# Normalisation averages moved into the norm group, and the order of GpSimd's two subtractions exchanged, in a two-branch depthwise convolution kernel

## The chip, the cores and the metric

The kernel runs on one core of a Trainium2 chip. The metric is the device time of one launch in microseconds (us). Five engines work side by side and meet only at semaphores: TensorE (PE in the profile, its weight loads apart as PEld), VectorE (DVE), ScalarE (ACT), GpSimd (POOL) and SyncE (SP), whose queue starts all DMAs.

## The reference

The input x is 32 images of 512 channels of 56 by 56. Per image:

```
xn = groupnorm(x, 32 groups of 16 channels, eps 1e-5)
f  = relu(W_conv @ xn + b_conv)                     # 512 -> 128 channels
g  = relu(W_conv @ mean(xn) + b_conv)               # one value per channel
kern1 = ((g*wk + bk)*wck + bck)    as 5x5 per channel
kern2 = ((g*wk2 + bk2)*wck2 + bck2) as 3x3, dilation 2
y1 = W_fuse @ depthwise(f, kern1) + b_fuse
y2 = W_fuse @ depthwise(f, kern2) + b_fuse
out = x + concat(y1, y2)
```

The norm is folded into the first convolution: the weights of an image are W_conv times one over the standard deviation (`wn`), and the mean goes into a bias, which two more columns of the first matmul of an image give.

## The kernel before, in words

An image is cut into 7 groups of 8 rows (448 columns), and the loops run over images and, inside, over steps j = 0 to 6. All products of float32 are made of an upper and a lower half: `x_hi`, `x_lo`, `wn_hi`, `wn_lo`, and so on, three matmuls for one product. In step j the engines do the following for group g = 7n + j:

- TensorE: `bands` twice (the depthwise convolutions as banded matmuls on the transposed f, even bank and odd bank, 21 matmuls each), `conv_in` for group g + 2 (12 matmuls into `f_bank`), `fuse` for the two output halves (12 matmuls into `y_banks`), and `bands` for the fresh even bank (21 matmuls).
- ScalarE: `round_x` (upper halves of x of group g + 3, four tiles), `round_band` for the even and the odd bank (`o_hi`), then for group g + 2 `make_f` (relu out of `f_bank`), `make_gf` (f times g) and `round_f` (upper half of f, `fp`).
- GpSimd: `split_x` (four `x_lo`) for group g + 3, and `rest_of_f` (lower half of f, `fp`) for group g + 2.
- VectorE: `rest_of_band` twice (`o_lo`), statistics of x of a group ten steps ahead (`channel_stats`), and `add_y` twice, which adds into the ring that is stored.
- SyncE's queue: the transpose of f (`ft<-fp`) for group g + 2, the store of group g - 1, a load 13 groups ahead.

Each engine runs its list in the order in which it is written; a wait holds up all that is behind it on that engine.

Once per image the norm of the next image (n + 1) is made, as a chain over four engines. Its steps are: `norm_channels` (VectorE, step 3, `chan`), `average_channels` (TensorE, L804), `norm_deviations` (VectorE, L669 `grp` and L671 `dev`), `square_deviations` (ScalarE, L469), `average_deviations` (TensorE, L809), `norm_variance` (VectorE, L675 `var`), `root` (ScalarE, L465), `norm_weights` (VectorE, L681 to L688, `wn`), `round_weights` (ScalarE, L474, `wn_hi`), `rest_of_weights` (GpSimd, L400, `wn_lo`). Beside it `split_shift` (GpSimd, L389 to L395) makes the two columns of the mean. The profile writes the square's output `dev2` as `dev`, and the small PSUM tiles of the chain (the averages, the root, the Newton steps) as `small_bank`.

NORM_FROM is 4, so the chain stands in step 4, the norm group. The new weights are first used by `conv_in` of step 5, which makes group 0 of image n + 1 (450 columns instead of 448), and which waits for `wn_lo` (`wn_ready`) and the shift (`pair_ready`) ahead of its first matmul. Before the change, TensorE has `average_channels` at the end of step 3 and `average_deviations` inside the `conv_in` of step 4, after the first of its four tiles.

Of the kernel before, what the change touches and what calls it, by code (L numbers as in the profile page):

```python
# [39 lines left out]
ROUND_LEAD = 3  # L40
# [32 lines left out]
def build(nc, x, w_conv, b_conv, wk, bk, wck, bck, wk2, bk2, wck2, bck2, w_fuse, b_fuse, out):  # L73
# [3 lines left out]
    with ExitStack() as ctx:  # L77
# [162 lines left out]
        def group_no(n, j):  # L240
            return GROUPS * n + j
# [102 lines left out]
        def _(pool):  # L344
# [25 lines left out]
            def split_x(g, j, at, tiles=range(CT)):  # L370
                s = small_slot(j)
                for t in tiles:
                    pool.wait_ge(xh_ready, CT * g + t + 1)
                    pool.tensor_tensor(x_lo[:, s, t, 0:CHUNK], x_ring[:, t, bass.ds(at, CHUNK)],  # L374
                                       x_hi[:, s, t, 0:CHUNK].bitcast(F32), ALU.subtract).then_inc(xl_ready, 1)

            def rest_of_f(g):
                pool.wait_ge(fh_ready, g + 1)
                if not isinstance(g, int) or g > 0:
                    pool.wait_ge(t_done, 16 * g)  # L380
                pool.tensor_tensor(fp[:, 1, :], f_all, fp[:, 0, :], ALU.subtract).then_inc(fl_ready, 1)  # L381
# [16 lines left out]
            def rest_of_weights(n):  # L398
                pool.wait_ge(wnh_ready, n + 1)
                pool.tensor_tensor(wn_lo[:, :, :], wn[:, :, :], wn_hi[:, :, :].bitcast(F32),  # L400
                                   ALU.subtract).then_inc(wn_ready, 1)

            def image(n, final):
                here, there = pool.snap(slot(n)), pool.snap(slot(n + 1))
                for j in range(GROUPS):
                    g, k, at = group_no(n, j + ROUND_LEAD), j + ROUND_LEAD, ahead(j, ROUND_LEAD, here, there)
                    if final and k >= GROUPS:
                        pass
                    elif j == NORM_FROM:
                        split_x(g, k, at, (0, 1))  # L410
                        split_shift(n + 1)
                        split_x(g, k, at, (2, 3))
                        rest_of_weights(n + 1)
                    else:
                        split_x(g, k, at)
                    if not final or j + CONV_LEAD < GROUPS:
                        rest_of_f(group_no(n, j + CONV_LEAD))

            split_x(0, 0, 0)

# [41 lines left out]
        def _(act):  # L462
# [4 lines left out]
            def square_deviations(n):  # L467
                act.wait_ge(dev_ready, n + 1)
                nc.scalar.activation(dev2[:, :], dev[:, :], ACT.Square).then_inc(dev2_ready, 1)  # L469
# [15 lines left out]
            def round_x(j, at, tiles):  # L485
                for t in tiles:
                    nc.scalar.activation(x_hi[:, small_slot(j), t, 0:CHUNK], x_ring[:, t, bass.ds(at, CHUNK)],  # L487
                                         ACT.Copy).then_inc(xh_ready, 1)
# [25 lines left out]
            def step(n, j, here, there, final=False):  # L514
                g = group_no(n, j)
                lead, rounds = g + CONV_LEAD, not (final and j + ROUND_LEAD >= GROUPS)
                convs = not (final and j + CONV_LEAD >= GROUPS)
                at = ahead(j, ROUND_LEAD, here, there)
                if rounds:

                    if j + ROUND_LEAD >= GROUPS:
                        act.wait_ge(x_loaded[j + ROUND_LEAD - GROUPS], loads_of(n + 1))
                    round_x(j + ROUND_LEAD, at, (0, 1))
                act.wait_ge(even_done, g + 1)
                round_band(even_bank, EVEN)
                if j == NORM_FROM and not final:
                    square_deviations(n + 1)
                act.wait_ge(odd_done, g + 1)
                round_band(odd_bank, ODD)
                if rounds:  # L530
                    round_x(j + ROUND_LEAD, at, (2,))
                    if j == NORM_FROM and not final:
                        root(n + 1)
                    round_x(j + ROUND_LEAD, at, (3,))
                if convs:
                    if j + CONV_LEAD == GROUPS:
                        image_biases(lead, n + 1)
                    make_f(lead)
                    make_gf(lead)
                    if j == NORM_FROM and not final:  # L540
                        round_weights(n + 1)
                    round_f(lead)

            def image(n, final):
                here, there = act.snap(slot(n)), act.snap(slot(n + 1))
# [31 lines left out]
        def _(dve):  # L577
# [149 lines left out]
            def step(n, j, here, there, stats_on, norms):  # L727
                g = group_no(n, j)
                at, before = ((here, there + HW - SEAM) if j == 0 else (here + j * CHUNK - SEAM, None))
                k = (j + STATS_LEAD) % GROUPS  # L730
                image_ahead = n + (j + STATS_LEAD) // GROUPS
                stats_at = (there if j + STATS_LEAD < 2 * GROUPS else here) + k * CHUNK

                if norms and j == NORM_FROM:
                    norm_deviations(n + 1)
                rest_of_band(even_bank, EVEN, even_split(g))
                rest_of_band(odd_bank, ODD, odd_split(g))
                if norms and j == NORM_FROM:
                    norm_variance(n + 1)
                if stats_on:  # L740

                    dve.wait_ge(x_loaded[k], loads_of(image_ahead))
                    dve.sem_inc(dve_paced, 1)
                    channel_stats(stats_at, k, (0,))
                if norms and j == NORM_FROM:
                    norm_weights(n + 1)
                elif stats_on and k == GROUPS - 1:

                    channel_stats(stats_at, k, (1, 2, 3)).then_inc(stats_done, 1)
                    norm_channels(image_ahead)  # L750
                elif stats_on:
                    channel_stats(stats_at, k, (1, 2))
                add_y(g, 0, at, before)
                if stats_on and k != GROUPS - 1:
                    channel_stats(stats_at, k, (1, 2, 3) if norms and j == NORM_FROM else (3,))
                add_y(g, 1, at, before)

            def image(n, later):
# [25 lines left out]
        def _(pe):  # L784
# [27 lines left out]
            def conv_in(g, j, first_of=None, between=None):  # L812

                width, s = CHUNK, small_slot(j)
                if first_of is not None:
                    width = CHUNK + 2
                    pe.wait_ge(pair_ready, first_of + 1)
                if not isinstance(g, int) or g > 0:
                    pe.wait_ge(f_ready, g)
                for t in range(CT):  # L820
                    pe.wait_ge(xl_ready, CT * g + t + 1)
                    if first_of is not None and t == 0:
                        pe.wait_ge(wn_ready, first_of + 1)
                    ins = three(f_bank[:, 0:width], (wn_hi[:, t, :], wn_lo[:, t, :]),
                                (x_hi[:, s, t, 0:width], x_lo[:, s, t, 0:width]), t == 0, t == CT - 1)
                    if between is not None and t == 0:
                        average_deviations(between)
                ins.then_inc(f_done, 1)

            def bands(view, band_row, j, fresh=False):  # L830
                top = 0 if j == 0 else -HALO
# [24 lines left out]
            def step(n, j, final=False):  # L856
                g = group_no(n, j)
                norm = j == NORM_FROM and not final
                more = not (final and j + CONV_LEAD >= GROUPS)
                lead = g + CONV_LEAD  # L860
                pe.wait_ge(t_done, 16 * (g + 1))
                bands(even_v, -HALO, j).then_inc(even_done, 1)
                bands(odd_v, BAND_ROWS - HALO, j, fresh=True).then_inc(odd_done, 1)
                if more:
                    conv_in(lead, j + CONV_LEAD, n + 1 if j + CONV_LEAD == GROUPS else None, n + 1 if norm else None)
                fuse(g, 0)
                last = final and j == GROUPS - 1
                if not last:
                    fuse(g, 1)

                bands(even_v, 2 * BAND_ROWS - HALO, j, fresh=True).then_inc(windows_read, 1)
                if last:
                    pe.wait_ge(windows_read, CHUNKS)
                    pe.sem_inc(even_done, 1)
                    fuse(g, 1)
                if j == NORM_FROM - 1 and not final:
                    average_channels(n + 1)

            def image(n, final):
                for j in range(GROUPS):  # L880
# [42 lines left out]
```

## Time and profile before

| | |
|---|---|
| median of three runs | 1762.73 us (1762.60 to 1762.98) |
| the profiled execution | 1761.91 us, its span 1760.2 us |
| busy: PE, POOL, DVE, ACT | 97%, 81%, 78%, 72% of the span |
| one image in steady state | some 52.9 us |

The span is the time between the first and last instruction of the execution that the profiler recorded. A busy share says how much of it an engine had something to do; where an engine waits and for whom is in the view of waits, and when in the timeline. The last two columns of a matmul's row in the timeline are its form and count; matmuls overlap, so the distance between two starts tells what one costs, not its duration.

### The profile page before, as it was taken

Reading aid. Unit: us, or ns where it says so; the run is one execution under the profiler, and the core shown is the slowest. Engines: PE = TensorE matmul, PEld = TensorE weight load, DVE = VectorE, ACT = ScalarE, POOL = GpSimd, SP = SyncE. Lnnn points to the kernel's source line nnn. Section 1 sums busy time; section 2 is a strip of 40 time slices with the busy share of each in tenths; the row PEclk is TensorE's granted clock in tenths of the full one; section 3 lists DMA queues with packets and bytes.
Section 4 is the critical chain, followed back from the end, with each engine's and each line's share of the span. In section 5 each row is a group of like instructions: output and inputs, shape, how many; then the busy total and the mean of one; then the engine's idle time right before and its main releaser. Section 6 shows DMA issues by size and latency. Waiting matters only on the chain.

```text
span 1760.2 us, 56627 instructions
## 1 busy us (share of the span) xinstructions
PE 1701.0 (97%) x19630; PEld 1563.4 (89%) x19630; DVE 1381.1 (78%) x2392; ACT 1265.8 (72%) x2179; POOL 1419.3 (81%) x1325
## 2 busy tenths in 40 slices
PE   1899999999999999999999999999999999999997
PEld 1788999999999999999999999999999999999996
DVE  7678887788887788887788887788887787887864
ACT  1677777777777777777777777777777777777773
POOL 5688888888888888888888888888888888888883
PEclk9999999999999999999999999999999999999999
DMA  8499999999999999999999999999999999999976
GB/s 280 115 287 301 299 304 313 300 304 297 303 302 313 302 303 297 304 300 313 304 299 301 302 302 313 302 299 303 300 304 313 301 299 304 299 306 312 298 202 190
DMA packets 646003, 514.49 MB, mean 292 GB/s; under 512 B 416224, under 2 KB 645856, under 8 KB 645984
## 3 DMA queue, kind: packets, MB, share of 16 engines
q1 hardware_dynamic: 645984, 514.25, 99.5%
q8 instruction: 10, 0.16, 0.0%
q14 instruction: 9, 0.07, 0.0%
HBM read 205.92 MB, written 205.52 MB: 234 GB/s over the span
## 4 chain that ended last, share of the span: by engine, by line
PE 59%; DMA 17%; POOL 7%; ACT 5%; DVE 5%; SPq 3%; issue 3%; POOLq 0%; DVEq 0%; ACTq 0%
DMA ft<-fp 11%; PE f_bank L786 7%; POOL fp L381 7%; PE f_bank L788 7%; PE f_bank L787 7%; PE y_banks L786 6%; DMA x_ring<-in_x_dram 6%; PE y_banks L787 6%; PE y_banks L788 6%; PE even_bank L841 4%; PE even_bank L842 4%; PE even_bank L843 4%; ACT fp L508 3%; DVE stats L595 2%; PE odd_bank L841 2%
## 5 line engine op out<-in xcount | busy, mean ns | idle before, releaser
L374 POOL TENSOR_TENSOR x_lo<-x_ring,x_hi 128x448 fp32r<-128x448 f32 x896 | 929.8, 1069 | 9.8 <-ACT x_hi L487 9.6
L595 DVE BATCH_NORM_STATS2 stats<-x_ring 128x6 f32 (+1 forms) x896 | 509.5, 615 | 206.2 <-DMA x_ring<-in_x_dram 206.0
L381 POOL TENSOR_TENSOR fp<-f_pair,fp 128x896 f16<-128x896 f32 x224 | 424.8, 1896 | 270.7 <-ACT fp L508 270.7
L723 DVE SCALAR_TENSOR_TENSOR x_ring<-y_banks,bfuse,x_ring 128x896 f32 (+3 forms) x512 | 513.5, 1018 | 58.2 <-PE y_banks L788 57.7
L487 ACT ACTIVATE x_hi<-x_ring 128x448 fp32r (+1 forms) x896 | 465.5, 566 | 0.0
L841 PE MATMUL even_bank<-band_hi,ft 128*128 128x96 f16 (+3 forms) x3136 | 389.3, 202 | 5.2 <-DMA ft<-fp 5.2
L842 PE MATMUL even_bank<-band_lo,ft 128*128 128x96 f16 (+3 forms) x3136 | 388.4, 202 | 0.0
L843 PE MATMUL even_bank<-band_hi,ft 128*128 128x96 f16 (+3 forms) x3136 | 387.3, 201 | 0.0
L786 PE MATMUL f_bank<-x_hi,wn_hi 128*128 128x448 f32 (+1 forms) x896 | 349.7, 390 | 5.7 <-POOL wn_lo L400 4.4
L841 PEld LDWEIGHTS even_bank<-band_hi,ft 128*128 128x128 f16 x3136 | 298.7, 98 | 52.3 <-issue 46.6
L786 PE MATMUL y_banks<-o_hi,wfuse_hi 128*128 128x448 f32 x898 | 328.1, 365 | 4.6 <-DVE o_lo L713 2.9
L787 PE MATMUL f_bank<-x_lo,wn_hi 128*128 128x448 f32 (+1 forms) x896 | 329.7, 368 | 0.0
L788 PE MATMUL f_bank<-x_hi,wn_lo 128*128 128x448 f32 (+1 forms) x896 | 329.5, 368 | 0.0
L787 PE MATMUL y_banks<-o_lo,wfuse_hi 128*128 128x448 f32 x898 | 327.4, 365 | 0.0
L788 PE MATMUL y_banks<-o_hi,wfuse_lo 128*128 128x448 f32 x898 | 326.6, 364 | 0.0
L843 PEld LDWEIGHTS even_bank<-band_hi,ft 128*128 128x128 f16 x3136 | 299.7, 98 | 0.0
L842 PEld LDWEIGHTS even_bank<-band_lo,ft 128*128 128x128 f16 x3136 | 299.5, 98 | 0.0
L496 ACT ACTIVATE f_pair<-f_bank,bias_f,f_scale 128x448 f32<-128x448 f32 x224 | 162.5, 726 | 169.5 <-PE f_bank L788 168.3
L508 ACT ACTIVATE fp<-f_pair 128x896 f16<-128x896 f32 x224 | 212.5, 949 | 80.2 <-DMA ft<-fp 73.8
L843 PE MATMUL odd_bank<-band_hi,ft 128*128 128x96 f16 (+1 forms) x1568 | 212.5, 205 | 0.0
L842 PE MATMUL odd_bank<-band_lo,ft 128*128 128x96 f16 (+1 forms) x1568 | 212.5, 205 | 0.0
L841 PE MATMUL odd_bank<-band_hi,ft 128*128 128x96 f16 (+1 forms) x1568 | 212.4, 205 | 0.0
(107 smaller groups left out, 2524.3 us busy)
## 6 DMA issues: line engine op xcount, KB each, us to landing
x_ring<-in_x_dram SPq DMA_DIRECT2D x224, 896.0 KB, 6.3
out_dram<-x_ring SPq DMA_DIRECT2D x224, 896.0 KB, 5.0
ft<-fp SPq DMA_TRANSPOSE x224, 4.1
wconv_raw<-in_L_conv_W_conv_dram SPq DMA_DIRECT2D x1, 256.0 KB
wfuse_raw<-in_L_conv_W_fuse_dram SPq DMA_DIRECT2D x1, 128.0 KB
bfuse<-in_L_conv_b_fuse_dram SPq DMA_DIRECT2D x2, 0.5 KB
taps_row<-in_L_conv_wck_dram SPq DMA_DIRECT2D x2, 0.0 KB
taps_row<-in_L_conv_bck_dram SPq DMA_DIRECT2D x2, 0.0 KB
```

Of the source, the lines that this page charges most:

```text
L374: pool.tensor_tensor(x_lo[:, s, t, 0:CHUNK], x_ring[:, t, bass.ds(at, CHUNK)], x_hi[:, s, t, 0:CHUNK].bitcast(F32), ALU.subtract).then_inc ...
L381: pool.tensor_tensor(fp[:, 1, :], f_all, fp[:, 0, :], ALU.subtract).then_inc(fl_ready, 1)
L487: nc.scalar.activation(x_hi[:, small_slot(j), t, 0:CHUNK], x_ring[:, t, bass.ds(at, CHUNK)], ACT.Copy).then_inc(xh_ready, 1)
L508: nc.scalar.activation(fp[:, 0, :], f_all, ACT.Copy).then_inc(fh_ready, 1)
L595: ins = nc.vector.bn_stats(stats[:, t, bass.ds(BN * k, BN)], x_ring[:, t, bass.ds(at, CHUNK)])
L723: ins = nc.vector.scalar_tensor_tensor(xs, y_halves[:, h, :, lo:hi], bfuse[:, h:h + 1], xs, ALU.add, ALU.add)
L786: nc.tensor.matmul(dst, w[0], m[0], start=start, stop=False)
L787: nc.tensor.matmul(dst, w[0], m[1], start=False, stop=False)
L788: return nc.tensor.matmul(dst, w[1], m[0], start=False, stop=stop)
L841: nc.tensor.matmul(dst, fh, bh, start=fresh and q == 0, stop=False, skip_group_check=True)
L842: nc.tensor.matmul(dst, fh, bl, start=False, stop=False, skip_group_check=True)
L843: ins = nc.tensor.matmul(dst, fl, bh, start=False, stop=q == TILES - 1, skip_group_check=True)
```

## The change

In the norm group `average_channels` moves on TensorE from the end of step 3 to behind the odd `bands` of step 4, and `average_deviations` from behind the first tile of `conv_in` to behind its last. VectorE's `norm_deviations` goes behind the two `rest_of_band`, and `norm_variance` behind the first two tiles of statistics. ScalarE's `square_deviations` goes behind the four `round_x`, `root` behind `make_f`, and `round_weights` behind `round_f`. On GpSimd the shift follows all four `x_lo`, and `rest_of_f` comes ahead of `rest_of_weights`. SyncE's list stays as it is. Numbers of instructions stay as they are on all engines.

```diff
@@ GpSimd, image @@
                     elif j == NORM_FROM:
-                        split_x(g, k, at, (0, 1))
+                        split_x(g, k, at)
                         split_shift(n + 1)
-                        split_x(g, k, at, (2, 3))
-                        rest_of_weights(n + 1)
...
                         rest_of_f(group_no(n, j + CONV_LEAD))
+                    if not final and j == NORM_FROM:
+                        rest_of_weights(n + 1)
@@ ScalarE, step @@
-                    if j == NORM_FROM and not final:
-                        root(n + 1)
...
                     make_f(lead)
+                    if j == NORM_FROM and not final:
+                        root(n + 1)
                     make_gf(lead)
+                    round_f(lead)
                     if j == NORM_FROM and not final:
                         round_weights(n + 1)
-                    round_f(lead)
@@ VectorE, step @@
-                if norms and j == NORM_FROM:
-                    norm_deviations(n + 1)
                 rest_of_band(even_bank, EVEN, even_split(g))
                 rest_of_band(odd_bank, ODD, odd_split(g))
                 if norms and j == NORM_FROM:
-                    norm_variance(n + 1)
+                    norm_deviations(n + 1)
...
                 if norms and j == NORM_FROM:
+                    channel_stats(stats_at, k, (1,))
+                    norm_variance(n + 1)
                     norm_weights(n + 1)
@@ TensorE @@
-                    if between is not None and t == 0:
-                        average_deviations(between)
                 ins.then_inc(f_done, 1)
+                if between is not None:
+                    average_deviations(between)
...
                 bands(odd_v, BAND_ROWS - HALO, j, fresh=True).then_inc(odd_done, 1)
+                if norm:
+                    average_channels(n + 1)
...
-                if j == NORM_FROM - 1 and not final:
-                    average_channels(n + 1)
```

From here on, a line number of the changed kernel is the old one less one from L401 on, so that its L803 and L808 are L804 and L809 of before. On TensorE, in the norm group of the loop, the second average stands between the first and the second tile of `conv_in` before:

```order
L787 MATMUL f_bank<-x_lo,wn_hi 128x448
L788 MATMUL f_bank<-x_hi,wn_lo 128x448
L809 MATMUL small_bank<-dev,group_avg 128x4 [waits dev2_ready]
L821 REGISTER_ALU
L786 MATMUL f_bank<-x_hi,wn_hi 128x448 [waits xl_ready]
```

Now the first average stands between the odd bands and `conv_in`, and the second behind `conv_in`, ahead of `fuse`:

```order
L842 MATMUL odd_bank<-band_hi,ft 128x8x10
L802 REGISTER_ALU
L803 MATMUL small_bank<-chan,group_avg 128x8 [waits chan_ready]
L818 REGISTER_ALU
L820 ISA [waits f_ready]
L785 MATMUL f_bank<-x_hi,wn_hi 128x448 [waits xl_ready]
...
L787 MATMUL f_bank<-x_hi,wn_lo 128x448
L808 MATMUL small_bank<-dev,group_avg 128x4 [waits dev2_ready]
L847 ISA
L849 REGISTER_ALU [waits ol_ready]
L785 MATMUL y_banks<-o_hi,wfuse_hi 128x448 [waits y_added]
```

Eleven more matmuls of the main work now stand between the two averages than stood behind the bands before.

On GpSimd, at the end of the norm group's list, before (`fp` is the lower half of f, `wn_lo` that of the weights):

```order
L395 TENSOR_TENSOR x_lo<-shift_pair,x_hi 128x4x2
L373 REGISTER_ALU
L374 ISA
L374 TENSOR_TENSOR x_lo<-x_ring,x_hi 128x448
...
L400 TENSOR_TENSOR wn_lo<-wn,wn_hi 128x512
L380 REGISTER_ALU
L381 TENSOR_TENSOR fp<-f_pair,fp 128x896
```

and now:

```order
L393 CAST x_hi<-shift_pair 128x4x2
L394 REGISTER_ALU
L395 TENSOR_TENSOR x_lo<-shift_pair,x_hi 128x4x2
L380 REGISTER_ALU
L381 TENSOR_TENSOR fp<-f_pair,fp 128x896
L400 TENSOR_TENSOR wn_lo<-wn,wn_hi 128x512
```

The weights' lower half, on which TensorE waits, now stands behind the lower half of f. On ScalarE, in the same step, the difference (the square L469 and the root L465 further up in the old list are left out):

```order
+L468 REGISTER_ALU
+L469 ACTIVATE dev<-dev 128x4
 L491 REGISTER_ALU
 L496 ACTIVATE f_pair<-f_bank,bias_f,f_scale 128x7x64
+L465 ACTIVATE small_bank<-var 128x4
 L501 ACTIVATE f_pair<-f_pair,gain 128x7x64
-L474 ACTIVATE wn_hi<-wn 128x512
 L507 REGISTER_ALU
 L508 ACTIVATE fp<-f_pair 128x896
+L474 ACTIVATE wn_hi<-wn 128x512
 L487 ISA
 L487 ACTIVATE x_hi<-x_ring 128x448
```

The square and the root now stand in the chain that makes f, and the weights' upper half behind that of f.

## Rows read from the trace of the kernel before

**Rows 1.** The page, part 1: busy time and share of TensorE.

```profile
PE 1701.0 (97%) x19630; PEld 1563.4 (89%) x19630; DVE 1381.1 (78%) x2392; ACT 1265.8 (72%) x2179; POOL 1419.3 (81%) x1325
```

**Rows 2.** The waits: who waited for whom: total us, times, longest.

```profile
PEld small_bank L804 <- DVE chan L664: 29.4, 14, 24.0
...
PEld small_bank L809 <- ACT dev L469: 11.6, 30, 0.9
```

**Rows 3.** Timeline of TensorE, one norm group: start, us, engine, line, instruction.

```profile
725.23 0.39 PE L804 MATMUL small_bank<-chan,group_avg 128*128 128x8 f32 x2
725.47 0.20 PE L841 MATMUL even_bank<-band_hi,ft 128*128 128x80 f16 x1
...
727.16 0.45 PE L786 MATMUL f_bank<-x_hi,wn_hi 128*128 128x448 f32 x1
...
727.66 0.36 PE L788 MATMUL f_bank<-x_hi,wn_lo 128*128 128x448 f32 x1
728.11 0.39 PE L809 MATMUL small_bank<-dev,group_avg 128*128 128x4 f32 x2
728.35 0.45 PE L786 MATMUL f_bank<-x_hi,wn_hi 128*128 128x448 f32 x1
...
735.23 0.45 PE L786 MATMUL f_bank<-x_hi,wn_hi 128*128 128x450 f32 x1
```

**Rows 4.** Timeline of TensorE, a step without a norm.

```profile
740.19 0.21 PE L841 MATMUL even_bank<-band_hi,ft 128*128 128x80 f16 x1
...
742.75 0.45 PE L786 MATMUL f_bank<-x_hi,wn_hi 128*128 128x448 f32 x1
...
745.06 0.37 PE L788 MATMUL f_bank<-x_hi,wn_lo 128*128 128x448 f32 x1
745.27 0.37 PE L786 MATMUL y_banks<-o_hi,wfuse_hi 128*128 128x448 f32 x1
```

**Rows 5.** Timelines of ScalarE and GpSimd, the chain of f without a norm.

```profile
738.51 0.73 ACT L496 ACTIVATE f_pair<-f_bank,bias_f,f_scale 128x448 f32<-128x448 f32 x1
740.05 0.95 ACT L508 ACTIVATE fp<-f_pair 128x896 f16<-128x896 f32 x1
745.47 0.73 ACT L496 ACTIVATE f_pair<-f_bank,bias_f,f_scale 128x448 f32<-128x448 f32 x1 [0.94 <-PE f_bank L788]
...
741.17 1.90 POOL L381 TENSOR_TENSOR fp<-f_pair,fp 128x896 f16<-128x896 f32 x1 [1.44 <-ACT fp L508]
743.02 4.15 POOL L374 TENSOR_TENSOR x_lo<-x_ring,x_hi 128x448 fp32r<-128x448 f32 x4
```

**Rows 6.** Timelines of GpSimd and TensorE in the set-up: weights to `conv_in`.

```profile
39.41 1.26 POOL L400 TENSOR_TENSOR wn_lo<-wn,wn_hi 128x512 fp32r<-128x512 f32 x1 [2.28 <-ACT wn_hi L474]
...
40.82 0.71 PE L786 MATMUL f_bank<-x_hi,wn_hi 128*128 128x450 f32 x1 [4.38 <-POOL wn_lo L400]
```

**Rows 7.** Timelines of TensorE and VectorE in the set-up: average to weights.

```profile
35.86 0.59 PE L809 MATMUL small_bank<-dev,group_avg 128*128 128x4 f32 x2 [0.69 <-ACT dev L469]
...
37.98 0.69 DVE L688 TENSOR_TENSOR wn<-wconv_t,small_bank 128x512 f32<-128x512 f32 x1
```

**Rows 8.** Timeline of VectorE: the odd band's lower half in a step without norm.

```profile
743.63 0.68 DVE L713 SCALAR_TENSOR_TENSOR o_lo<-odd_bank,o_scale,o_hi 128x448 fp32r<-128x448 f32 x1 [0.17 <-ACT o_hi L511]
```

**Rows 9.** Timelines of VectorE and GpSimd around `dev`, the norm group of rows 3.

```profile
727.14 0.16 DVE L669 COPY grp<-small_bank 128x8 f32<-128x8 f32 x1
727.33 0.48 DVE L671 TENSOR_TENSOR dev<-chan,grp 128x4 f32<-128x4 f32 x1
...
726.66 2.07 POOL L374 TENSOR_TENSOR x_lo<-x_ring,x_hi 128x448 fp32r<-128x448 f32 x2
```

**Rows 10.** Line L671 in the view of one line: ns min/median/max.

```profile
L671 DVE TENSOR_TENSOR dev<-chan,grp x32: 161/364/923, 35.4 to 1680.4; 128x4 f32<-128x4 f32 x32
```

**Rows 11.** Timeline of TensorE, a norm group with a late `chan`.

```profile
830.98 0.20 PE L843 MATMUL even_bank<-band_hi,ft 128*128 128x80 f16 x1
...
831.35 0.39 PE L804 MATMUL small_bank<-chan,group_avg 128*128 128x8 f32 x2 [0.17 <-DVE chan L664]
```

More of the change, by code:

```diff
@@ L525, in step @@
                 round_band(even_bank, EVEN)
-                if j == NORM_FROM and not final:
-                    square_deviations(n + 1)
                 act.wait_ge(odd_done, g + 1)
@@ L530, in step @@
                 if rounds:
-                    round_x(j + ROUND_LEAD, at, (2,))
-                    if j == NORM_FROM and not final:
-                        root(n + 1)
-                    round_x(j + ROUND_LEAD, at, (3,))
+                    round_x(j + ROUND_LEAD, at, (2, 3))
+                if j == NORM_FROM and not final:
+                    square_deviations(n + 1)
                 if convs:
@@ L538, in step @@
                     make_f(lead)
+                    if j == NORM_FROM and not final:
+                        root(n + 1)
                     make_gf(lead)
+                    round_f(lead)
                     if j == NORM_FROM and not final:
                         round_weights(n + 1)
-                    round_f(lead)
             def image(n, final):
@@ L754, in step @@
                 if stats_on and k != GROUPS - 1:
-                    channel_stats(stats_at, k, (1, 2, 3) if norms and j == NORM_FROM else (3,))
+                    channel_stats(stats_at, k, (2, 3) if norms and j == NORM_FROM else (3,))
                 add_y(g, 1, at, before)
```

## The prediction

> **What bounds the kernel now.** I read the busy shares first: TensorE is busy 97% of the span [rows 1], and most of the rest is the set-up. Then the waits, for what is left of TensorE's idle time inside the loop. The views count it best on the weight loader: it waited for `dev`'s square ahead of L809 in 30 cases, 11.6 us, and for `chan` ahead of L804 in 14 cases, 29.4 us, of which 24.0 is the set-up [rows 2]. A loader idles 0.21 us ahead of any load that has a float32 matmul in front, so L809's real stall is 11.6 - 30 x 0.21 = 5.3 us; L804's is 29.4 - 24.0 = 5.4 us. Together 10.7 us over 31 images, 0.35 us each. In the timeline of one norm group the reader sees the first of the two: f_bank L788 starts at 727.66, the next matmul could start 0.20 later, and L809 starts at 728.11: 0.25 us lost [rows 3]. So TensorE's list is the bound, an image is its matmuls plus 0.35 us, and that 0.35 us is all that can be won. Whatever the change makes late for TensorE is paid in full, 31 times.
>
> **The change, on TensorE's list.** The first average costs 0.24 us where it stands (L804 at 725.23, the next matmul at 725.47) [rows 3], and I take the same behind the odd bands. The second costs 0.24 us (728.11 to 728.35), and 0.09 us more because the float32 weights behind it are no longer covered; both stay. The order itself thus costs or brings nothing; only the waits change.
>
> Both old stalls go: `chan` has 1.7 us more (42 band matmuls, 725.47 to 727.16 in the old order [rows 3]), and the square has eleven matmuls more. I credit 10.7 us. Is what comes next in time? I count from Z, the end of the odd bands of step 4; in the rows of a step without norm Z is 742.75, the start of `conv_in` [rows 4]. The first average takes Z to 0.24, `conv_in` takes 745.27 - 742.75 = 2.52 us, so L809 can start at Z + 2.76. VectorE's o_lo of the odd bank starts at Z + 0.88 (743.63) and takes 0.68 [rows 8]; `grp` starts just ahead of its end, Z + 1.47, and `dev` 0.19 us later (727.14 to 727.33 [rows 9]), Z + 1.66. From the end of `dev` to L809 it is 0.30 us (727.81 to 728.11 [rows 3, 9]). If `dev` runs at once the second average is ready at Z + 2.2, 0.5 us early. The odd bank's o_lo is even earlier than before, so `fuse` behind it waits for nothing.
>
> **The weights' lower half** is where I expect the loss. TensorE needs it at the `conv_in` of step 5. When is that? L809 at Z + 2.76 takes 0.24 + 0.09; the 12 matmuls of `fuse` 12 x 0.202 = 2.42; the 63 band matmuls up to the next `conv_in` 742.75 - 740.19 = 2.56 for one such set [rows 4]. That is Z + 8.07. It agrees with the old list: Z is 727.16 there, 735.23 the start, 8.07, with 0.25 of stall in it and 0.24 for L804 outside it [rows 3].
>
> GpSimd now does the lower half of f first, and that can't start before f is there. The last matmul of `conv_in` starts at Z + 2.56; `make_f` follows 0.41 us later (745.06 to 745.47), `round_f` 1.54 us after that (738.51 to 740.05), GpSimd's fp 1.12 us after (741.17), its next operation 1.85 us after (743.02) [rows 4, 5]. So `wn_lo` starts at Z + 2.56 + 0.41 + 1.54 + 1.12 + 1.85 = Z + 7.48; it takes 1.26 us, and TensorE starts 0.15 us behind its end (40.67 to 40.82) [rows 6]: Z + 8.89. TensorE stood ready at Z + 8.07, so it waits 0.82 us; with the root's own place in ScalarE's list, which I put between 0 and 0.11 us, 0.82 to 0.93: I take 0.85. It is not the weights' own chain that is late: L809 at Z + 2.76, wn 2.12 us later (35.86 to 37.98) and 0.69 long [rows 7] is Z + 5.6, and wn_hi after it is done by Z + 6.4 (one activation of that size more), one microsecond before GpSimd gets to it. Before, `wn_lo` stood ahead of the fp and was hidden behind TensorE's `fuse` and bands. All that queues behind the waiting `conv_in` is TensorE's whole list, so the 0.85 us are a loss of the same size.
>
> The earlier half of f has no value of its own: the trace has one wait of TensorE for `ft`, at the loop's start, and none after, so an earlier transpose is time in hand. The shift, now behind all four x_lo, is hidden by GpSimd's wait for f: the x_lo are done by Z + 3.9 (below), the shift is four small operations, and fp comes at Z + 5.6.
>
> So far: (0.85 - 0.35) x 31 = +15.5 us.
>
> **VectorE and GpSimd at `dev`.** The subtraction has 4 elements and lasts from 161 to 923 ns [rows 10]. In the norm group of rows 9 it starts at 727.33 and ends at 727.81, and the two x_lo of GpSimd, which run from 726.66 to 728.73, change over half-way at 727.69: it ends 0.12 us after the change. I read this as `dev` (both inputs in SBUF) waiting until a GpSimd operation ends. With Z = 726.92 (727.16 less the 0.24 of L804, which no longer stands ahead) the changes of x_lo lie at Z + 0.77, Z + 1.81, Z + 2.85, and the last x_lo ends at Z + 3.9. `dev` at Z + 1.66 still meets the second: end Z + 1.93, no stall. Where VectorE is late by over 0.15 to 0.2 us, it meets the third: end Z + 2.97, L809 at Z + 3.27, a stall of 0.5 us; var then waits behind two tiles of statistics and the root behind it holds up f and GpSimd's fp, by some 0.7 us together, of which the stall itself hides 0.5. Such an image costs 0.51 + 0.16 = 0.67 us more. VectorE's lateness is that of `chan`: L804 at 831.35 instead of 831.02 [rows 11] is an image late by 0.33 us. Of the 31, eleven are late by 0.19 or more in the timeline, like this one: 11 x 0.67 = +7.4 us.
>
> The Trainium skill has this rule (SBUF — State Buffer, "Who interferes with whom"): a VectorE instruction with two SBUF inputs contends with a GpSimd instruction that reads SBUF, and whichever is first holds the shared port for the whole of its instruction. The trace agrees, with the 161 to 923 ns. By the rule the sum has the 7.4 us in it, and without it would be 15.5.
>
> **The sum.** 15.5 + 7.4 = +22.9 us on the profiled execution's 1761.9 us, which is 0.8 us under the median: 1762.7 + 22.9 = 1785.6 us, say 1785.5, +1.3%.
>
> **The rivals.** A: as above, the weights late by 0.85 us and some `dev` late. With the eleven varying from 0 to 20 this is 1778 to 1792. Chance 0.72.
>
> B: `dev` misses the change at Z + 1.81 in nearly all images, because it starts a little later than I counted (0.15 us decides). Then 31 x 0.67 = 20.8 in place of 7.4: 1799 us. The rule of the skill named above is this mechanism. For it: the margin is small. Against: `o_lo` starts at 0.88 in all steps without a norm. Chance 0.15.
>
> C, faster: the weights come in time. It needs `wn_lo` to be ready at Z + 8.07, 0.8 us earlier than I have it, which would be so if TensorE's list up to the `conv_in` of step 5 took longer than I count, or if the chain of f was what paced the loop in truth: the transposes stand at the head of the chain of waits. Then f's earlier half pays, and both old stalls are gone: 1762.7 - 10.7 = 1752 us. Against it: each of the five links is a distance between two starts in the trace, and TensorE shows no wait for `ft`. Chance 0.07.
>
> D, no change: `wn_lo` is late by 0.35 us only, as much as was lost before: 1759 to 1766 us. It needs half a microsecond of error in the sum. Chance 0.04. The last 0.02 is for something else, a larger loss.
>
> **How the numbers follow.** The forecast is A's 1785.5. The range from 1773 (weights late by 0.7 us, no `dev` late) to 1799 (B) leaves out C, D, the outliers and the part of B above it, some 0.2. Faster by over 0.2% has 0.07, within 0.2% (3.5 us, about what a measurement of this kernel can tell from no change) 0.04, slower 0.89.
>
> **What would show it.** In the changed profile TensorE should wait for GpSimd's `wn_lo` (L400) ahead of the 450-column `conv_in`, some 31 times, 0.8 to 0.9 us each, 26 us; the waits for `chan` should be gone. The waits for the square of `dev` should be there in some images only, at 0.5 us; if all have it, B. An image should take 53.4 us without and 54.1 us with it. If the wait for `wn_lo` isn't there, my sum for the chain of f is wrong, and C holds.

## The result, and the profile after

The changed kernel takes 1784.11 us (median of four, 1781.44 to 1784.52) against 1762.66 us, a ratio of 1.0120 (95% interval 1.0107 to 1.0133): slower by 1.2%. The forecast was 1785.5 us. The profiled execution took 1784.52 us, its span is 1782.8 us; the span before is 1760.2 us, so 22.6 us are to be found between the two traces.

The page of the changed kernel, part 1:

```profile
PE 1701.1 (95%) x19630; PEld 1565.3 (88%) x19630; DVE 1384.1 (78%) x2393; ACT 1270.2 (71%) x2179; POOL 1419.4 (80%) x1325
```

TensorE's busy time is what it was [rows 1], 1701.1 for 1701.0 us. All of the 22.6 us is waiting. Its waits in the changed kernel, and those of its weight loader, PEld (who waited for whom, total us, times, longest):

```profile
PE f_bank L785 <- POOL wn_lo L400: 26.4, 32, 4.4
PEld small_bank L803 <- DVE chan L663: 24.3, 2, 24.0
...
PEld small_bank L808 <- ACT dev L469: 10.9, 13, 1.9
...
PE small_bank L808 <- ACT dev L469: 6.2, 12, 1.5
```

The PEld lines are to be held against rows 2. The wait for `chan` was 29.4 us in 14 cases and is 24.3 us in two, of which 24.0 us is the set-up's. The wait for the square of `dev` was there in 30 cases, at most 0.9 us, and is there in 13, at most 1.9 us. New is TensorE's wait for `wn_lo`: 4.4 us in the set-up, as before, and 22.0 us in the 31 norm groups. The view counts from the modelled end of the last matmul, which overlaps the next. The distance between two starts is the fuller measure, here in one norm group of the changed kernel, TensorE's timeline (start, duration):

```profile
735.09 0.36 PE L803 MATMUL small_bank<-chan,group_avg 128*128 128x8 f32 x2
...
737.65 0.37 PE L787 MATMUL f_bank<-x_hi,wn_lo 128*128 128x448 f32 x1
737.86 0.28 PE L808 MATMUL small_bank<-dev,group_avg 128*128 128x4 f32 x2
738.00 0.45 PE L785 MATMUL y_banks<-o_hi,wfuse_hi 128*128 128x448 f32 x1
...
743.07 0.20 PE L842 MATMUL odd_bank<-band_hi,ft 128*128 128x80 f16 x1
744.00 0.44 PE L785 MATMUL f_bank<-x_hi,wn_hi 128*128 128x450 f32 x1 [0.72 <-POOL wn_lo L400]
```

Z, the end of the odd bands, is 735.09. L808 starts at Z + 2.77 with no stall. A band matmul hands over after 0.04 us, and here it is 0.93: 0.89 us lost. Such distances, summed over the loop, give 27.0 us ahead of the 31 `conv_in` of new weights and 7.5 us ahead of 12 of the L808, together 34.5; the same count over the trace before gives 6.6 us ahead of L804 and 4.6 us ahead of L809, together 11.2. The difference is 23.3 us, the 22.6 us of the spans but for the small rest.

GpSimd and ScalarE in the same norm group, from their timelines:

```profile
740.72 1.90 POOL L381 TENSOR_TENSOR fp<-f_pair,fp 128x896 f16<-128x896 f32 x1 [0.78 <-ACT fp L508]
742.58 1.27 POOL L400 TENSOR_TENSOR wn_lo<-wn,wn_hi 128x512 fp32r<-128x512 f32 x1
...
738.06 0.73 ACT L496 ACTIVATE f_pair<-f_bank,bias_f,f_scale 128x448 f32<-128x448 f32 x1 [0.89 <-PE f_bank L787]
738.68 0.16 ACT L465 ACTIVATE small_bank<-var 128x4 f32<-128x4 f32 x1
738.82 0.67 ACT L501 ACTIVATE f_pair<-f_pair,gain 128x448 f32<-128x448 f32 x1
739.60 0.95 ACT L508 ACTIVATE fp<-f_pair 128x896 f16<-128x896 f32 x1
740.70 0.63 ACT L474 ACTIVATE wn_hi<-wn 128x512 fp32r<-128x512 f32 x1 [0.15 <-DVE wn L687]
```

f's relu is at Z + 2.97, GpSimd's half of f at Z + 5.63, `wn_lo` at Z + 7.49, TensorE at Z + 8.91. The weights' upper half was finished at 741.33, 1.25 us before GpSimd began the lower one: it stood behind f, not behind its own chain.

### The profile page after: what moved, and what is told of

Read it like the earlier page. It is cut to its first block, busy times and chain, and to the rows that moved or that the text cites. A ratio compares the mean times of both kernels' runs of the same rounds, so it can differ in the third digit from the quotient of the medians.

```text
span 1782.8 us, 56628 instructions
## 1 busy us (share of the span) xinstructions
PE 1701.1 (95%) x19630; PEld 1565.3 (88%) x19630; DVE 1384.1 (78%) x2393; ACT 1270.2 (71%) x2179; POOL 1419.4 (80%) x1325
## 4 chain that ended last, share of the span: by engine, by line
PE 51%; DMA 18%; POOL 10%; ACT 8%; DVE 6%; issue 4%; SPq 3%; POOLq 0%; ACTq 0%; DVEq 0%
DMA ft<-fp 12%; PE f_bank L785 7%; POOL fp L381 7%; PE f_bank L787 6%; PE f_bank L786 6%; DMA x_ring<-in_x_dram 5%; PE y_banks L785 5%; PE y_banks L786 5%; PE y_banks L787 5%; ACT fp L508 4%; PE even_bank L840 3%; PE even_bank L841 3%; PE even_bank L842 3%; POOL wn_lo L400 2%; ACT x_hi L487 2%
## 5 line engine op out<-in xcount | busy, mean ns | idle before, releaser
L594 DVE BATCH_NORM_STATS2 stats<-x_ring 128x6 f32 (+1 forms) x897 | 509.8, 614 | 178.3 <-DMA x_ring<-in_x_dram 178.0
L508 ACT ACTIVATE fp<-f_pair 128x896 f16<-128x896 f32 x224 | 213.1, 951 | 82.4 <-DMA ft<-fp 72.4
```

Source lines behind the costliest of these rows:

```text
L508: nc.scalar.activation(fp[:, 0, :], f_all, ACT.Copy).then_inc(fh_ready, 1)
L594: ins = nc.vector.bn_stats(stats[:, t, bass.ds(BN * k, BN)], x_ring[:, t, bass.ds(at, CHUNK)])
```

## The other loss: `dev` and the end of a GpSimd operation

In ten of the later images the norm group looks like this one of the changed kernel (timelines of VectorE, GpSimd, TensorE):

```profile
467.48 1.16 DVE L670 TENSOR_TENSOR dev<-chan,grp 128x4 f32<-128x4 f32 x1
...
465.42 4.13 POOL L374 TENSOR_TENSOR x_lo<-x_ring,x_hi 128x448 fp32r<-128x448 f32 x4
...
465.69 0.36 PE L803 MATMUL small_bank<-chan,group_avg 128*128 128x8 f32 x2
...
468.93 0.38 PE L808 MATMUL small_bank<-dev,group_avg 128*128 128x4 f32 x2 [0.31 <-ACT dev L469]
```

`dev` starts at Z + 1.79, 0.13 us later than in the image above, and takes 1.16 us instead of 0.17. The row of four x_lo hides where each ends; a shorter window shows the third by itself:

```profile
467.46 1.16 POOL L374 TENSOR_TENSOR x_lo<-x_ring,x_hi 128x448 fp32r<-128x448 f32 x1
```

It had just begun, and ends at 468.62; `dev` ends at 468.64. The 0.12 us behind the change of x_lo that the prediction gives comes of halving such a row; by single operations the gap is smaller and always the same. In five traces with both inputs in SBUF (the kernel before, the changed one and, of the runs below, weights first, the exchange alone and the averages alone) 90 `dev` take over 0.25 us, and all of them end 0.01 to 0.02 us behind the end of a GpSimd operation. TensorE stalls 0.47 us here. An image without this takes 53.5 us, with it 54.0 to 54.3.

## The experiments

**Weights first again, on GpSimd alone.** The edit of the changed kernel:

```diff
-                    if not final or j + CONV_LEAD < GROUPS:
-                        rest_of_f(group_no(n, j + CONV_LEAD))
                     if not final and j == NORM_FROM:
                         rest_of_weights(n + 1)
+                    if not final or j + CONV_LEAD < GROUPS:
+                        rest_of_f(group_no(n, j + CONV_LEAD))
```

> The changed kernel with GpSimd's order alone undone: the weights' lower half ahead of f's again, the averages and ScalarE's order as changed. Theory (the weights' lower half stands behind f's and TensorE waits for it): wn_hi is done at Z + 6.3, wn_lo at Z + 7.6, ahead of TensorE's Z + 8.07, so the 31 waits of 0.88 us go: 1784.1 - 27 = 1757 us, up to 1762 if f, now 0.7 us later than in the kernel before, makes the transposes late. The waits for the square of dev in some ten images stay (6 us). Rival (the averages' new place or the root and square in the chain of f cost the time): stays at 1780 to 1784 us.

Measured: 1787.18 us (1786.03 to 1789.74), 1.0133 (1.0118 to 1.0149) times the kernel before. My theory gave 1757 to 1762 us, and the kernel takes 25 us more than its upper end. The rival's 1784 us was nearer, and its reason holds in part: with the late averages something pays whichever result goes first. The view of waits of this kernel:

```profile
DVE stats L594 <- DMA x_ring<-in_x_dram: 282.8, 170, 3.7
...
ACT fp L508 <- DMA ft<-fp: 236.3, 192, 2.8
...
PE small_bank L808 <- ACT dev L469: 15.6, 15, 1.5
...
PE f_bank L785 <- POOL wn_lo L400: 5.7, 6, 4.4
```

The wait for `wn_lo` did go, from 22.0 to 1.3 us outside the set-up. What came in its place is the other end of the exchange. One norm group of this kernel (timeline of GpSimd; Z is 895.57):

```profile
902.57 1.28 POOL L400 TENSOR_TENSOR wn_lo<-wn,wn_hi 128x512 fp32r<-128x512 f32 x1 [1.54 <-ACT wn_hi L474]
903.81 1.90 POOL L381 TENSOR_TENSOR fp<-f_pair,fp 128x896 f16<-128x896 f32 x1
```

GpSimd sits idle for 1.54 us until the weights' upper half is there. The later averages made that half late, and here VectorE is late too: its `dev` starts at Z + 2.29 (897.86) instead of 1.66. f's lower half starts at Z + 8.24, against 5.63 in the changed kernel and 6.81 in the kernel before (733.73 in its trace, where Z is 726.92); I had expected 0.7 us later than in the kernel before, and it is 1.4. ScalarE then waits for the transposes (236.3 us against 72.4 in the changed kernel), the loads stand behind the transposes in SyncE's queue, and VectorE's statistics wait for them (282.8 us against 178.0). By the distances between starts TensorE loses 18.6 us ahead of L808, 5.5 us at the bands, 7.5 us in and ahead of `fuse` and 4.3 us ahead of `conv_in`. So with the averages late, f first or weights first costs the same; the changed kernel's order is no worse than the old one, given its averages.

**The exchange alone, in the kernel before.** On ScalarE as below, and on GpSimd `rest_of_weights(n + 1)` behind `rest_of_f` in the same way:

```diff
                     make_gf(lead)
+                    round_f(lead)
                     if j == NORM_FROM and not final:
                         round_weights(n + 1)
-                    round_f(lead)
```

> The kernel before with the exchange alone (f ahead of the weights on ScalarE and GpSimd), the averages in their old places. Theory: L496 at 730.46, fp upper half 732.0, lower half 733.1, wn_lo 735.0 to 736.2, TensorE at 736.4 instead of 735.23, a wait of 1.15 us in 31 images: 1762.7 + 36 = 1798 us (1794 to 1801). Rival (the chain of f paces the loop, an earlier f pays): below 1762 us. Rival (the averages' place is the loss): 1762 us, no change.

Measured: 1798.63 us (1798.06 to 1799.08), 1.0194 (1.0178 to 1.0209). Its waits of TensorE (line numbers one higher than in the kernel before):

```profile
PE f_bank L787 <- POOL wn_lo L400: 35.2, 32, 4.4
```

30.8 us outside the set-up, 35.8 us by the distances, 1.15 us in each of 31 images. With the averages in their old places an f that comes 0.6 us earlier brings nothing at all, and the weights behind it cost their full lateness. Both rivals fall.

**The averages alone.** GpSimd as in the first experiment, and on ScalarE:

```diff
                     make_gf(lead)
-                    round_f(lead)
                     if j == NORM_FROM and not final:
                         round_weights(n + 1)
+                    round_f(lead)
```

> The averages alone in their new places, the weights ahead of f on both ScalarE and GpSimd as in the kernel before. Theory (the later averages make the weights late, 5.6 to 6.3 us behind Z, and whichever of f and weights comes second on GpSimd costs): about as the first experiment, 1785 to 1790 us, since f's upper half, too, now waits for the weights. Rival (the averages' move by itself saves its 12 us, and the exchange is the whole loss): 1751 to 1758 us.

Measured: 1783.78 us (1782.61 to 1784.87), 1.0121 (1.0105 to 1.0136). This is 1.2 us under the lower end that I gave, but with the first experiment's picture: TensorE waits for `wn_lo` in 3 cases only, and

```profile
DVE stats L594 <- DMA x_ring<-in_x_dram: 280.3, 169, 3.6
...
PE small_bank L808 <- ACT dev L469: 17.4, 16, 1.5
```

The averages' new places save the wait for `chan`, and give back more by a late f. The move and the exchange each lose alone (by their ratios, +1.2% and +1.9%), and together lose no more than the move does.

**`dev` from PSUM, in the changed kernel.**

```diff
-                nc.vector.tensor_tensor(dev[:, :], chan[:, :, 0], grp[:, :, 0], ALU.subtract)
+                nc.vector.tensor_tensor(
+                    dev[:, :], chan[:, :, 0], small_bank[:, 0:2 * CT].rearrange("p (t s) -> p t s", s=2)[:, :, 0],
+                    ALU.subtract)
```

> The changed kernel, dev computed from the average in PSUM instead of its copy in SBUF, so that it has one input in SBUF. Theory (dev waits for the end of a GpSimd operation because both inputs are in SBUF): dev lasts 0.16 us in every image, the waits of TensorE for its square go in all but the first two images (ten waits of 0.5 us), the waits for wn_lo stay at 0.88: 1784.1 - 5.5 = 1778.5 us. Rival (dev waits for its own semaphore or for the writes of the operations ahead): dev still lasts up to 1.2 us and the time stays at 1782 to 1784.

Measured: 1780.04 us (1779.54 to 1781.92), 1.0091 (1.0076 to 1.0107) times the kernel before, where the changed kernel has 1.0120. The line of `dev` in this kernel (ns min/median/max):

```profile
L670 DVE TENSOR_TENSOR dev<-chan,small_bank x32: 157/158/159, 35.1 to 1699.0; 128x4 f32<-128x4 f32 x32
```

and TensorE's waits:

```profile
PE f_bank L787 <- POOL wn_lo L400: 29.2, 32, 4.4
...
PE small_bank L810 <- ACT dev L469: 1.5, 2, 0.8
```

All 32 take 157 to 159 ns, against 161 to 923 before [rows 10] and 161 to 1178 in the changed kernel. One SBUF input less, and the wait is gone; its rival falls. The wait for `wn_lo` is a little larger, 24.8 us outside the set-up.

**`dev` from PSUM, in the kernel before** (the same edit).

> The kernel before with the same edit of dev. Theory: dev lasts 0.16 instead of 0.36 us (median), the waits ahead of L809 (5 us) go, those for chan stay: 1757 to 1758 us. Rival (what is won at L809 comes back as a later chan, since the two waits add up to 0.25 to 0.35 us in all images): 1761 to 1763 us, no change.

Measured: 1759.21 us (median of eleven, 1757.07 to 1762.79), 0.9976 (0.9967 to 0.9985). The gain is real, 0.24% or 4.2 us, where I expected 5. The rival holds for a part: PEld's wait for `chan` rose,

```profile
PEld small_bank L806 <- DVE chan L664: 31.5, 18, 24.0
```

from 29.4 us in 14 cases [rows 2].

**The weights in tiles, in the changed kernel.**

On GpSimd, and on TensorE ahead of each tile's matmuls in `conv_in`:

```diff
-                pool.tensor_tensor(wn_lo[:, :, :], wn[:, :, :], wn_hi[:, :, :].bitcast(F32),
-                                   ALU.subtract).then_inc(wn_ready, 1)
+                for t in range(CT):
+                    pool.tensor_tensor(wn_lo[:, t, :], wn[:, t, :], wn_hi[:, t, :].bitcast(F32),
+                                       ALU.subtract).then_inc(wn_ready, 1)
...
-                    if first_of is not None and t == 0:
-                        pe.wait_ge(wn_ready, first_of + 1)
+                    if first_of is not None:
+                        pe.wait_ge(wn_ready, CT * first_of + t + 1)
```

> The changed kernel, its order kept, but GpSimd makes the weights' lower half tile by tile (four operations of 128 columns instead of one of 512), and TensorE waits for each tile ahead of that tile's matmuls. Theory (the whole loss is that TensorE stands 0.88 us at the first conv_in of an image, since wn_lo comes behind f): the first tile is ready at Z + 7.48 + 0.37 + 0.15 = Z + 8.0, ahead of TensorE's Z + 8.07, so the waits go and the time is 1784.1 - 27 = 1757 us (the ten late dev stay). Rival (in the first experiment nothing was won by earlier weights, so another wait of the same size takes the place at once): 1775 to 1787 us.

Measured: 1757.12 us (1754.78 to 1759.64), 0.9968 (0.9955 to 0.9981). This is the run that settles it: the order of all engines is the changed kernel's, only the grain of one operation and its wait is other, and 27 us are gone (1.5% by the two ratios). Unlike in the first experiment no other wait takes the place, because f stays where it was. The line of `wn_lo` in this kernel:

```profile
L401 POOL TENSOR_TENSOR wn_lo<-wn,wn_hi x128: 448/466/488, 39.4 to 1686.3; 128x128 fp32r<-128x128 f32 x128
```

and TensorE's waits:

```profile
PE small_bank L809 <- ACT dev L470: 7.2, 12, 1.5
...
PE f_bank L786 <- POOL wn_lo L401: 4.8, 2, 3.6
```

A tile takes 0.47 us, not the 0.37 that I had. In most images without a late `dev` the first ends at some Z + 7.95, and TensorE goes on at Z + 8.02 without a stall.

**Both mended:** the tiles of the last experiment and the `dev` of the two before it, in the changed kernel.

> As the run with the weights in tiles, and dev from PSUM as well. Theory: both waits gone, TensorE's list alone is left: 1762.7 - 12 = 1751 to 1752 us, faster than the kernel before. Rival (the x loads pace VectorE and with it the loop): 1757 us or more.

Measured: 1751.58 us (1751.30 to 1752.73), 0.9939 (0.9926 to 0.9953): faster than either kernel, 0.6% under the one before. TensorE's waits in the loop are down to:

```profile
PE f_bank L788 <- POOL wn_lo L401: 4.2, 3, 3.6
...
PE small_bank L811 <- ACT dev L470: 1.8, 3, 0.8
```

of which the 3.6 us are the set-up's. Against the kernel before with `dev` from PSUM (0.9976) this is another 0.37%, which the averages' new places bring once nothing behind them is late.

**Weights first, with `dev` from PSUM.**

```diff
-                    if not final or j + CONV_LEAD < GROUPS:
-                        rest_of_f(group_no(n, j + CONV_LEAD))
                     if not final and j == NORM_FROM:
                         rest_of_weights(n + 1)
+                    if not final or j + CONV_LEAD < GROUPS:
+                        rest_of_f(group_no(n, j + CONV_LEAD))
...
-                nc.vector.tensor_tensor(dev[:, :], chan[:, :, 0], grp[:, :, 0], ALU.subtract)
+                nc.vector.tensor_tensor(
+                    dev[:, :], chan[:, :, 0], small_bank[:, 0:2 * CT].rearrange("p (t s) -> p t s", s=2)[:, :, 0],
+                    ALU.subtract)
```

> The kernel of the first experiment (weights' lower half ahead of f's, averages as changed) with dev from PSUM. In that one f's lower half starts at Z + 8.2 instead of Z + 5.6, the transposes, the loads behind them in the queue and VectorE are later, and dev meets the third or fourth change of GpSimd's operations in 15 images (15.6 us of waits ahead of L809). Theory (the late f makes VectorE late, and the port multiplies it): the waits for dev's square shrink to under 4 us, and the waits for wn_lo and for ft and o_lo stay: 1787 - 12 = 1775 us. Rival (the port plays no part in it): stays at 1785 to 1788.

Measured: 1776.49 us (1775.76 to 1777.32), 1.0081 (1.0065 to 1.0096). Its waits:

```profile
DVE stats L594 <- DMA x_ring<-in_x_dram: 285.3, 182, 3.6
...
PE small_bank L810 <- ACT dev L469: 3.0, 8, 0.8
```

By the ratios the edit is worth 0.52% or 9 us here (1.0133 to 1.0081) and 0.29% or 5 us in the changed kernel: where VectorE is late, `dev` meets the wrong change more often. 14 us over the kernel before stay, with the late f: the statistics wait for loads as long as in the first experiment. That the loads are late because they queue behind late transposes was read from the traces and not tried by itself.

## Why the prediction was right, and where it was not

- **What bounds the kernel.** Right. TensorE's busy time did not move, and the ideal I gave, 1762.7 less the waits, 1752 us, is what the version without waits takes (1751.6).
- **Both old stalls go.** Right for `chan`. For the square it holds in 19 images; in the others the stall is larger than before. The reason was miscounted: `conv_in` has 12 matmuls, three of them stood ahead of L809 before, so nine were added and not eleven; and the first average moved back as well. From the first average to the second it is 2.77 us now, against 2.63 before without a stall, which is only 0.14 us more. The rest of the time in hand comes from `dev`, which starts 1.66 us behind the first average instead of 2.10 (725.23 to 727.33 [rows 3, 9]).
- **The weights' lower half.** Right link by link: fp at Z + 5.63 (forecast 5.63), `wn_lo` at 7.49 (7.48), TensorE at 8.91 (8.89). It was ready at 8.02 (743.07 and the 0.04 of a band matmul; forecast 8.07), as L808 costs 0.14 us behind `conv_in` and not 0.24. I took 0.85 us, it is 0.87 on average (27.0 / 31).
- **`dev`.** Right as a mechanism, shown by the run with PSUM. In number, ten of the later images and the first two, where I had eleven. An extra cost of 0.67 us each was too much: an image with it takes 54.0 to 54.3 against 53.5, so 0.5 us in most. The 0.16 us that I added for the root did not come: where L808 stalls 0.47 us, GpSimd's half of f is also 0.47 us later (Z + 6.10) and no more. The term was 7.4 us; with `dev` from PSUM the changed kernel is 4.1 us shorter by the medians and 5.0 us by the spans (1782.8 to 1777.8). The distances ahead of L808 do give 7.5 us, but because the first image alone stalls 1.65 us, two and a half times what I put for one. So it is in part luck that the sum, 22.9 us, meets the 22.6 us of the spans so closely.
- **"The earlier half of f has no value of its own."** For the f that it was written for, the sentence stands: the exchange alone has f earlier and gains nothing by it, and the 22.6 us add up without a term for it. The reason that I gave is the step that failed. I read f's time in hand off TensorE's waits for `ft` alone. With the late averages and GpSimd's old order f's half comes at Z + 8.24, TensorE still waits for `ft` only 6.8 us in 4 cases, and yet the loop pays 18.6 us ahead of L808 and some 17 us elsewhere, by a path that I had not looked at: as the traces read, through the loads and VectorE. The predicted time doesn't rest on it, but the first expectation did, and missed by 25 us.
- **Rivals.** C (the weights in time, or an earlier f that pays, 1752 us) fell with the 31 waits in the changed kernel's trace and with the exchange alone, 1798.6 us. B (all images miss, 1799) did not come, but the margin was smaller than the 0.15 us that I gave it: `dev` is at Z + 1.66 in most images, is still in time at 1.73 and misses at 1.76. D did not come.

## What to carry to other kernels

When a once-per-image chain is moved later on a saturated engine to hide its first links, its last link moves too: count the distance from the new start to the last consumer, through every engine's list, before counting the stall that goes. Where two results wait for the same slow engine and both are due, exchanging them only chooses who is late; splitting the one that is consumed in pieces, with a wait for each piece, removed 27 us at a cost of 0.45 us of GpSimd time per image. What an earlier or later result is worth must be read in the schedule that the change makes, and on every engine's waits, not on those of the bound engine in the schedule of before.

## What the runs showed of the hardware

A four-element subtraction on VectorE with both inputs in SBUF took up to 1178 ns beside GpSimd's operations of up to 1.16 us, and whenever it was long it ended 0.01 to 0.02 us behind the end of one of them; with one input in PSUM it took 157 to 160 ns in all 32 cases of each of the four runs that have it. The Trainium skill names the cause (SBUF — State Buffer, "Who interferes with whom": the two share a port, which is held for a whole instruction), and the trace agrees. A further thing that I had not expected: GpSimd's subtraction of 128 columns takes 466 ns and that of 512 columns 1276 ns. The four pieces overlap a little, so from the first start to the start of the next operation they take 1.68 us against 1.23 for the one: cutting it costs 0.45 us, and the first piece is there after 0.47 us.
